# Attention scores: plain and masked-block scores issued together, row maxima transposed into the fills' banks, a new slot order

### What does this kernel compute?

```python
# x: (8, 512, 128), 16 heads of 8 columns each, causal attention, then a routed feed-forward
h = _layernorm(x, axis=-1) * (1 + ca) + sa
qkv = h @ W_qkv + b_qkv                       # q, k, v: (8, 16, 512, 8)
scores = jnp.einsum('bhqd,bhkd->bhqk', q, k) / np.sqrt(DK)
scores = jnp.where(causal[None, None], scores, -jnp.inf)
attn = jax.nn.softmax(scores, axis=-1)
out = jnp.einsum('bhqk,bhkd->bhqd', attn, v)
x = x + ga * (out @ W_out + b_out)
h = _layernorm(x, axis=-1) * (1 + cb) + sb
x = x + gb * _L0_ffn_ref(h, gate_w, w1, w2, w3)   # top-2 of 8 experts
```

### What was edited?

Each head's two score products are issued together (`s0` to `s3`), and the exponentials follow pair by pair: two of `ab_ps`, then one of `c_ps`. The transposed maxima go into a bank of `max_ps` in place of `c_ps`, so that the two banks take eleven uses in turn in a slot; the second fill of a slot waits until ScalarE has negated them. The transpose stands after `s0`, and the ten fills stand in groups of two and one. The value products wait once, for all ten masks. On ScalarE the copies of keys, sums and values are moved between and behind the pairs.

```diff
-SLOT_ORDER = "a0 f w0 f t a1 f w1 f c0 c1 f a2 f w2 f a3 f w3 c2 f c3 f".split()
+SLOT_ORDER = "s0 t s1 f2 w0 f2 w1 f1 w2 w3 f2 s2 f1 s3 f2".split()
...
+        def bank_of_fill(v, par, f):
+            if isinstance(v, int) and v < 2:
+                return (v * (NF + 1) + f) % 2
+            return (PRO_FILLS + 1 + par * (NF + 1) + 1 + f) % 2
+        def bank_of_transpose(par):
+            return (PRO_FILLS + 1 + par * (NF + 1)) % 2
...
-                if not (isinstance(v, int) and v == 0 and f < 2):
+                if not (isinstance(v, int) and v == 0 and f < 2) and not (f == 0):
                     pe.wait_ge(red_done, v * NF + f - 1)
-                bank = max_ps[f % 2]
+                if f == 1 and not (isinstance(v, int) and v == 0):
+                    pe.wait_ge(neg_done, v)
+                bank = max_ps[bank_of_fill(v, gv % 2, f)]
...
-            def transpose_max(v, par):
+            def transpose_max(v, par, bank):
                 pe.wait_ge(red_done, v * NF + NF)
-                if not first(v, 2):
-                    pe.wait_ge(exp_c, v * 2 - 2)
                 for i in range(TB):
-                    last = nc.tensor.transpose(c_ps[0:HG, i * 128:(i + 1) * 128], row_max[:, par, i, :], ident[:])
+                    last = nc.tensor.transpose(max_ps[bank][0:HG, i * 128:(i + 1) * 128], row_max[:, par, i, :], ident[:])
...
-            def scores_c(b, g, u, j):
-                par = g % 2
-                if j == 0 and ahead(u, 1):
-                    pe.wait_ge(neg_done, u + 2)
                 if j % 2 == 0 and not (first(u, 1) and j == 0):
-                    pe.wait_ge(exp_c, u * 2 + j // 2)
+                    pe.wait_ge(exp_c, pair)
...
-                if kt == 2:
+                if kt == 0:
                     pe.wait_ge(masked, u * 10 + 10)
-                if kt == 0:
-                    pe.wait_ge(masked, u * 10 + 9)
...
+            def exps(b, g, u, pair, between=lambda: None):
+                par = g % 2
+                if pair == 0 and not first(u, 2):
+                    act.wait_ge(pv_done, u - 1)
+                for j in (0, 1):
+                    act.wait_ge(ab_done, u * HG + 2 * pair + j + 1)
+                    nc.scalar.activation(probs[:, par, pair, 1024 * j:1024 * (j + 1)], ab_ps[:, 1024 * j:1024 * (j + 1)],
+                                         ACT.Exp, scale=scale).then_inc(exp_ab, 1)
+                    if j == 0:
+                        between()
                 act.wait_ge(c_done, u * 2 + pair + 1)
-                nc.scalar.activation(probs[:, g % 2, pair, 2048:PAIR], c_ps[:], ACT.Exp, scale=scale).then_inc(exp_c, 1)
+                nc.scalar.activation(probs[:, par, pair, 2048:PAIR], c_ps[:], ACT.Exp, scale=scale).then_inc(exp_c, 1)
...
             def slot(b, g, u):
-                if not first(u, 2):
-                    act.wait_ge(pv_done, u - 1)
-                exp_ab_of(g, u, 0)
-                if ahead(u, 1):
-                    negate_max(u + 1, 1 - g % 2)
-                exp_ab_of(g, u, 1)
-                exp_c_of(g, u, 0)
-                augment(b, g, u)
-                exp_ab_of(g, u, 2)
+                def next_maxima():
+                    if ahead(u, 1):
+                        negate_max(u + 1, 1 - g % 2, bank_of_transpose(g % 2))
+
+                exps(b, g, u, 0, next_maxima)
                 if ahead(u, 1):
                     if not first(u, 1):
                         act.wait_ge(c_done, u * 2)
                     own_keys(*where(b, g, 1), u + 1)
-                exp_ab_of(g, u, 3)
                 if not first(u, 1):
                     copy_sums(*where(b, g, -1), u - 1)
-                exp_c_of(g, u, 1)
+                exps(b, g, u, 1)
+                augment(b, g, u)
```

More of the change, by code:

```diff
@@ L362, in attention_phase @@
         U = NB * G
+        PRO_FILLS = 2 * NF
         def batches(eng, slot):
@@ L440, in maxima @@
                     dve.wait_ge(fill_done, v * NF + f + 1)
-                    at = f % 2
+                    at = bank_of_fill(v, par, f)
                     if masked_by_pe(parts):
@@ L488, in fill, with scores @@
                 last.then_inc(fill_done, 1)
-            def transpose_max(v, par):
+            def transpose_max(v, par, bank):
                 pe.wait_ge(red_done, v * NF + NF)
-                if not first(v, 2):
-                    pe.wait_ge(exp_c, v * 2 - 2)
                 for i in range(TB):
-                    last = nc.tensor.transpose(c_ps[0:HG, i * 128:(i + 1) * 128], row_max[:, par, i, :], ident[:])
+                    last = nc.tensor.transpose(max_ps[bank][0:HG, i * 128:(i + 1) * 128], row_max[:, par, i, :], ident[:])
                 last.then_inc(max_T_done, 1)
-            def scores_ab(b, g, u, j):
-                par = g % 2
+            def scores(b, g, u, j):
+                par, pair = g % 2, u * 2 + j // 2
                 if j == 0:
@@ L547, in _ @@
                 fill(0, 0, 0, f)
-            transpose_max(0, 0)
+            transpose_max(0, 0, NF % 2)
             for f in range(NF):
@@ L554, in slot, with next_fill @@
                 fills = list(range(NF)) if ahead(u, 2) else []
+                def next_fill():
+                    if fills:
+                        fill(*where(b, g, 2), u + 2, fills.pop(0))
                 for part in SLOT_ORDER:
                     kind, n = part[0], int(part[1:] or 0)
[L557 to L560, removed]
+                    if kind == "s":
+                        scores(b, g, u, n)
                     elif kind == "t" and ahead(u, 1):
-                        transpose_max(u + 1, 1 - par)
+                        transpose_max(u + 1, 1 - par, bank_of_transpose(par))
                     elif kind == "w" and not first(u, 1):
                         weigh(u - 1, 1 - par, n)
-                    elif kind == "f" and fills:
-                        fill(*where(b, g, 2), u + 2, fills.pop(0))
+                    elif kind == "f":
+                        for _ in range(n):
+                            next_fill()
             batches(pe, slot)
@@ L574, in _, with negate_max @@
             scale = DK ** -0.5
-            def negate_max(v, par):
+            def negate_max(v, par, bank):
                 act.wait_ge(max_T_done, v + 1)
-                nc.scalar.activation(neg_max[:, par, :].bitcast(F32R), c_ps[0:HG, :], ACT.Copy, scale=-1.0).then_inc(neg_done, 1)
+                nc.scalar.activation(neg_max[:, par, :].bitcast(F32R), max_ps[bank][0:HG, :], ACT.Copy,
+                                     scale=-1.0).then_inc(neg_done, 1)
             def own_keys(b, g, u):
@@ L608, in copy_sums @@
                 nc.scalar.activation(out_T[:, g % 2, :], o_ps[:], ACT.Copy).then_inc(o_copied, 1)
-            negate_max(0, 0)
+            negate_max(0, 0, NF % 2)
             own_keys(0, 0, 0)
             def slot(b, g, u):
-                if not first(u, 2):
-                    act.wait_ge(pv_done, u - 1)
-                exp_ab_of(g, u, 0)
-                if ahead(u, 1):
-                    negate_max(u + 1, 1 - g % 2)
-                exp_ab_of(g, u, 1)
-                exp_c_of(g, u, 0)
-                augment(b, g, u)
-                exp_ab_of(g, u, 2)
+                def next_maxima():
+                    if ahead(u, 1):
+                        negate_max(u + 1, 1 - g % 2, bank_of_transpose(g % 2))
+                exps(b, g, u, 0, next_maxima)
                 if ahead(u, 1):
```

### Where does the old version spend its time?

The page is one execution under the profiler, slowest core; times in us unless marked ns, Lnnn a source line. Parts: engine busy times, 40 slices in busy tenths (PEclk is TensorE's granted clock), DMA queues, the critical chain, the costliest instruction groups (busy, mean ns, idle before and its releaser), DMA issues. The chain is left out here.

```text
span 753.8 us, 15701 instructions
## 1 busy us (share of the span) xinstructions
PE 584.2 (77%) x4065; PEld 414.4 (55%) x4105; DVE 532.1 (71%) x1540; ACT 424.8 (56%) x765; POOL 402.0 (53%) x592
## 2 busy tenths in 40 slices
PE   3668998999999999999555343159999999999910
PEld 2433555555555555555354342148888888888810
DVE  6957777777777777777058996946666666666587
ACT  2653777777777777778420332315555555555532
POOL 5120655555555555556336563535666666666425
PEclk9985999999999999999975555569999999999965
DMA  5100222222222222222397610001111111112175
GB/s 147 26 5 22 61 75 73 75 74 74 74 74 76 73 76 74 75 74 85 114 256 234 191 41 29 0 16 41 47 47 43 49 42 48 42 46 50 30 190 155
DMA packets 52934, 56.98 MB, mean 76 GB/s; under 512 B 8480, under 2 KB 34592, under 8 KB 52896
## 3 DMA queue, kind: packets, MB, share of 16 engines
q1 hardware_dynamic: 47216, 45.96, 21.8%
q0 software_dynamic: 4672, 9.45, 4.6%
q10 hardware_dynamic: 1008, 1.11, 0.6%
HBM read 25.04 MB, written 17.56 MB: 57 GB/s over the span
## 5 line engine op out<-in xcount | busy, mean ns | idle before, releaser
L449 DVE CUSTOM_DVE_ANT_0 b_unused<-b_max_ps,b_above 128x512 f32<-128x512 f32 (+2 forms) x384 | 186.1, 512 | 72.4 <-PE b_max_ps L483 67.1
L647 POOL TENSOR_SCALAR_AFFINE_SELECT b_probs<-b_probs 128x256 f32<-128x256 f32 (+1 forms) x320 | 109.3, 361 | 145.8 <-ACT b_probs L597 118.9
L597 ACT ACTIVATE b_probs<-b_ab_ps 128x1024 f32<-128x1024 f32 x128 | 130.2, 1018 | 9.6 <-PE b_ab_ps L511 6.9
L483 PE MATMUL b_max_ps<-k_bf,q_own 128*128 (+4 forms) x473 | 118.1, 310 | 18.5 <-DVE b_above_bf L456 5.9
L541 PE MATMUL b_o_ps<-b_probs,v_aug 128*32 128x512 f32 (+3 forms) x1024 | 94.9, 444 | 11.9 <-POOL b_probs L647 6.2
L1225 POOL DMA_INDIRECT y_rows<-d_y,dst x72 | 70.9, 984 | 55.3 <-DVE d_y L1392 55.3
L483 PEld LDWEIGHTS b_max_ps<-k_bf,q_own 128*128 128x128 bf16 x512 | 40.1, 98 | 98.8 <-DVE b_row_max L449 35.1
L511 PE MATMUL b_ab_ps<-q_pack,b_k_own 128*128 128x512 f32 (+2 forms) x384 | 91.9, 348 | 1.8 <-issue 1.0
L1219 POOL DMA_INDIRECT d_h<-h_rows,src x72 | 69.7, 968 | 33.7 <-issue 21.5
L1378 DVE TENSOR_TENSOR d_g<-d_silu,d_ps 128x512 f32<-128x512 f32 x72 | 49.5, 688 | 53.8 <-ACT d_silu L1326 37.4
L511 PEld LDWEIGHTS b_ab_ps<-q_pack,b_k_own 128*128 128x128 f32 x384 | 63.1, 191 | 14.1 <-ACT b_probs L597 2.1
(11 more groups left out here) (201 smaller groups left out, 1193.6 us busy)
## 6 DMA issues: line engine op xcount, KB each, us to landing
sums<-out_T SPq DMA_DIRECT2D x32, 256.0 KB, 2.0
k_pack<-k_hi SPq DMA_DIRECT2D x64, 64.0 KB, 2.0
q_pack<-q_hi SPq DMA_DIRECT2D x64, 64.0 KB
w_lo<-in_w_T SPq DMA_DIRECT2D x4, 1024.0 KB, 9.2
d_y_both<-y_rows SPq DMA_DIRECT2D x8, 512.0 KB, 7.2
a_x<-in_x SPq DMA_DIRECT2D x4, 512.0 KB, 8.3
q_own<-q_bf SPq DMA_DIRECT2D x128, 8.0 KB
k_pack<-k_lo SPq DMA_DIRECT2D x32, 64.0 KB, 1.9
```

What stands on the lines that cost most here:

```text
L449: last = nc.vector.tensor_tensor_reduce(unused[:, at, c:c + n], max_ps[at][:, c:c + n], above[:, L - n:L], 1.0, -LOWEST, ALU.add, ALU.max, ...
L483: last = nc.tensor.matmul(bank[:, c:c + 128 * (i + 1)], q_own[:, gv, j, i * 128:(i + 1) * 128], k_bf[:, bass.ds(bv * L, 128 * (i + 1))], s ...
L597: nc.scalar.activation(probs[:, g % 2, j // 2, 1024 * (j % 2):1024 * (j % 2 + 1)], ab_ps[:, 1024 * (j % 2):1024 * (j % 2 + 1)], ACT.Exp, s ...
L647: nc.gpsimd.affine_select(out=p, in_=p, pattern=pattern, compare_op=ALU.is_ge, fill=0.0, base=0, channel_multiplier=-1).then_inc(masked, 1)
```

### How long did it take before?

| what | before |
| --- | --- |
| median of three runs | 755.63 us (753.08 to 756.32) |
| profiled execution's own time | 755.63 us |
| its span | 753.8 us |
| TensorE busy | 584.2 us, 77% |
| VectorE busy | 532.1 us, 71% |
| ScalarE busy | 424.8 us, 56% |
| GpSimd busy | 402.0 us, 53% |
| granted TensorE clock, mean of the span | 0.89 |

### What was expected?

The prediction took VectorE's reduction cycle as the bound: 8.8 us plus a gap of 0.2 to 0.4, some 9.1 us a slot against 9.26. Saving 0.15 us over 31 slots, 4 to 5 us, it forecast 751.5 us, range 740 to 764.

### What happened to the run time?

Slower: a run takes 1.0% more time than it did.

| | before | after |
| --- | --- | --- |
| median | 754.36 us (752.15 to 756.32) | 762.07 us (761.45 to 762.44) |
| profiled execution's own time | 755.63 us | 767.32 us |
| its span | 753.8 us | 765.6 us |
| first to last transposes (31 slots) | 291.3 us, 9.40 us a slot | 301.7 us, 9.66 us in a steady slot |

The ratio is 1.0102, with a 95% interval of 1.0068 to 1.0136. The profiled execution of the changed kernel was itself some 5 us longer than the timed ones; one early slot of it took 11.72 us, so that its 31 slots take 9.73 us on average. From the third slot on all agree within 0.04 us, and the difference of the medians, 7.7 us, is that of the slots: 31 × (9.66 − 9.40) = 8.1.

What follows compares the result with a forecast made beforehand.

Steps and rivals of the forecast that it cites:

- a loop of reductions, transposes, s1 and first fill: Attention slot: ten VectorE reductions, then transposes, s1 and first fill close a cycle that sets the slot, some 9.1 us.
- The length of that loop, put at 9.1 us: Attention slot of the changed kernel: 8.8 us of reductions, transposes, s1 and first fill, plus a VectorE gap.
- 7.1 us of reductions: VectorE, each slot: ten reductions one after the other take 7.1 us of the cycle.
- 1.7 us from the last of them to the next slot's first: Between slots: transposes 0.36 us to next matmul, s1 0.71 and 0.2 for its 256 columns, first fill about 0.4.
- a gap of 0.2 to 0.4 us while w2 and w3 run: VectorE during value products w2 and w3: idle 0.2 to 0.4 us a slot, added to the 8.8 us.
- The base, put at 9.26 us: Attention slot of the kernel before the change: 9.26 us, from 27 negations in 250 us.
- the wait for the queries' DMA: TensorE's first fill: its query wait, 5.7 us over 27 slots, 0.2 each, goes since two scores now precede it.
- the wait for the one bank of key block 2: TensorE's third score product: the change adds a wait for the one bank of the masked block; no separate size given.
- The other side that was named: VectorE's chain breaks twice a slot, fills awaiting banks and negation: 9.5 us, 763 us; slower by over 0.5% had chance 0.27.
- TensorE and the exponentials alone: TensorE's slot without VectorE's cycle: 8.6 us of work plus about 0.3 of waits for the exponentials.

### Why was the prediction wrong?

The main cause of the slowdown: with the transposes right behind the first score product and the last two fills right ahead of it, VectorE's chain of reductions became part of the loop that sets a slot (last reduction, transposes, s1, the fills with their reductions, last reduction), and that loop is 9.66 us long where the old order ran at 9.40. Halving the reductions, with TensorE's and ScalarE's work as it was, took the changed kernel from 762.1 to 744.8 us (slots of 9.14 us); the same halving took 2.4 us off the kernel before (753.4 to 751.0 us, ratio 0.9953).

- **That a loop of reductions, transposes, s1 and first fill would set the slot: right.** In the changed kernel's trace the transposes of one slot, at 218.69 us, start 0.05 us after the last reduction ends, and its pieces add up to 9.66 us. Shortening the exponential of key block 2, on the rival path through ScalarE, by 0.2 us twice a slot left the slot at 9.65 us (761.1 us for 762.1).
- **The length of that loop, put at 9.1 us: the step that failed.** It was summed from 7.1 us of reductions, 1.7 us from the last of them to the next slot's first, and a gap of 0.2 to 0.4 us while w2 and w3 run. The first two came out near: 6.9 us and 1.71 us. The gap is the term that was too small: VectorE stands idle for 0.57 us at w2 and w3, and three more times, which were put at nothing, for 0.21, 0.11 and 0.17 us, each behind a fill whose weight load had waited for its bank. That is 1.06 us in place of 0.2 to 0.4. What the sum left out is the time from a fill to its reduction, which it gave to the first fill alone: the sixth fill starts 0.58 us before VectorE takes it up, and VectorE idles for as long.
- **The base, put at 9.26 us: mis-sized.** It came from counting 27 negations in 250 us, where one more or less is 0.3 us. From first to last transposes, 31 slots in 291.3 us, it is 9.40. This error worked the other way: against the right base a loop of 9.1 us would have promised 9 us of gain.
- **That the wait for the queries' DMA would vanish, 0.2 us a slot: right, but mis-sized.** The changed trace has no such wait. With the queries not reloaded, the kernel before went from 753.4 to 743.9 us and its slots from 9.40 to 9.06 us, so it was worth 0.3. The wait list had put only 5.7 us in 250 to it, and 1.1 of weight loads; in other slots it stood under VectorE's name, as at 211.94 us of that trace, where a reduction that this fill does not need had happened to end 0.06 us before. The change did win this back, and lost it with 0.26 us on top.
- **That the wait for the one bank of key block 2 would fall on the third score product: wrong place.** It falls on s0's second part, 0.31 us at 218.26 us of the changed trace; the run with the short exponential shows that it cost nothing there.
- **The other side that was named, VectorE's chain breaking twice in a slot of 9.5 us with 763 us, came in direction and nearly in number:** 762.1 us. Part of this is luck: the slot is 9.66 us and the base 9.40, and 9.5 on 9.26 has nearly the same difference (0.24 us for 0.26). The chain breaks at five places, and not at the negation: the second fill's reduction follows the first without a gap.
- **That TensorE and the exponentials alone would allow about 8.9 us: too short.** With VectorE's reductions halved the slot is 9.14 us: the second pair's exponentials, s0's part of key block 2, transposes, negation, second fill and TensorE back to s2 are a loop too, and in that trace its waits come last (no run shortened it there). With the transposes moved behind s1, the last reduction no longer held them and the second fill waited 0.77 us for the negation: by this trace the second loop had grown to 9.89 us, and the kernel took 771.4 us.

TensorE's busy share was a poor guide as well. It rose from 46.36 to 48.48 us in 50, with the same matmuls and fewer slots in the stretch. The Trainium skill says this of its reading (Perfetto Trace Analysis, Identifying the Most-Contended Engine): matmul busy share is a poor measure of the distance to what the engine can do, since matmuls are pipelined. This case's trace agrees that it is a poor measure: in 250 us TensorE's busy time went from 232.4 to 242.1 us while the time for the same work grew. Not all of that rise is real: in these 250 us the trace of the kernel before lacks the matmul records of 34 of 425 fill weight loads, the changed one of 1 of 416. How much of it is waiting that reads as work is not shown.

### What carries over to other kernels?

When a reordering puts the last producer of one round close ahead of its consumer, write the loop out, transfer by transfer, with every delay from a write to its reader; sums of busy time are too short by all of these. Count how many loops run through the instruction that is moved: here two do, and moving it from one side to the other of a score product gave 771.4 us for 762.1. Take the period of a loop from the first and last of its rounds, not from a count in a window.

### What did the runs show of the hardware that was not expected?

- Halving the columns of a reduction does not halve it: the two-operand reduction of 512 columns took 692 ns on average, and of 256 columns 425; the plain one took 689 and 422. The Trainium skill has a formula for the single-precision two-operand addition (VectorE: DVE Perf Modes, The TRN2 errata): columns plus 151, over 0.96 GHz. By it 512 columns take 691 ns and 256 take 424; both rows agree, and here one operand lies in a bank that TensorE filled.
- From the start of a 512-column fill on TensorE to the start of its reduction on an idle VectorE passed 0.58 us, though the fill keeps TensorE from its next work for some 0.2 us only: two neighbouring fills, 1024 columns in all, start at 224.12 us and s2 behind them at 224.54.
- A TensorE that waits in every slot can read as 97% busy: beside the 48.48 of 50 us, the weight loads of fills stood idle for reductions for 60.8 us of 250.
